# Cross attentions of a two-layer decoder: one score step ahead of the last turn of maxima, one output turn a step later, normalisations placed earlier on VectorE, and copies after transposes shared by two engines

**Trace summary.** One profiled execution on the slowest core, in us unless ns is written; L12 is line 12 of the kernel. 1 busy time (PEld: TensorE's weight loads), 2 busy tenths in 40 slices (PEclk: granted clock), 3 DMA queues, 4 the chain that ended last, 5 costly groups with the idle time before them and its releaser, 6 DMA issues.

```text
span 209.4 us, 3971 instructions; the slowest of 8 cores (208.2 to 209.4 us)
## 1 busy us (share of the span) xinstructions
PE 172.7 (82%) x1484; PEld 100.7 (48%) x1484; DVE 116.9 (56%) x320; ACT 132.5 (63%) x208; POOL 83.5 (40%) x202
## 2 busy tenths in 40 slices
PE   7998989879777999899299996995269999897864
PEld 2375566658366544343057563432035544332643
DVE  0457887763344997653241748551756987621142
ACT  7676687366465497676338397886637388583450
POOL 8038888259960352348504003839200323110000
PEclk9999999999999999999859999799959999999699
DMA  5911000039977000000000000029000000000000
GB/s 136 241 63 13 3 7 4 5 111 260 172 153 214 11 0 3 0 0 5 9 5 0 0 0 0 3 85 142 2 3 0 0 3 2 0 3 0 0 0 25
DMA packets 7298, 8.81 MB, mean 42 GB/s; under 512 B 3401, under 2 KB 5065, under 8 KB 7273
## 3 DMA queue, kind: packets, MB, share of 16 engines
q1 hardware_dynamic: 6137, 5.75, 11.8%
q0 software_dynamic: 992, 2.36, 5.5%
q10 hardware_dynamic: 144, 0.39, 0.7%
HBM read 7.48 MB, written 0.98 MB: 40 GB/s over the span
## 4 chain that ended last, share of the span: by engine, by line
PE 61%; DVE 23%; ACT 9%; issue 5%; DVEq 0%
PE ps L659 11%; DVE mx L1374 7%; PE ps L589 6%; PE ps L616 5%; PE ps L949 3%; ACT probs L1125 3%; PE ps L768 3%; PE ps L811 2%; PE ps L471 2%; PE ps L604 2%; PE ps L623 2%; PE ps L817 2%; PE ps L627 2%; PE ps L696 2%; PE ps L825 1%
## 5 line engine op out<-in xcount | busy, mean ns | idle before, releaser
L1125 ACT ACTIVATE probs<-ps 128x1024 f32<-128x1024 f32 (+1 forms) x48 | 45.7, 954 | 14.5 <-PE ps L637 8.4
L1374 DVE TENSOR_REDUCE mx<-ps 128x1 f32<-128x512 f32 x64 | 40.5, 684 | 10.6 <-PE ps L589 10.5
L589 PE MATMUL ps<-ks_c,qc 128*128 128x512 bf16 x64 | 22.3, 386 | 1.3 <-DVE mx L1374 0.7
L392 POOL CAST nat<-mx 128x4 bf16<-128x4 f32 x16 | 3.2, 201 | 48.5 <-DVE mx L1374 48.5
L659 PE MATMUL ps<-probs,v_c 128*32 128x256 f32 x256 | 19.6, 389 | 1.0 <-ACT probs L1125 0.5
L616 PE MATMUL ps<-qc,ks_c 128*128 128x256 bf16 x128 | 19.3, 273 | 0.0
L1390 DVE RECIPROCAL rden<-ps 128x8 f32<-128x8 f32 x20 | 4.1, 206 | 26.9 <-PE ps L768 26.8
L471 PE MATMUL ps<-mask_qk,identb 128*128 128x512 bf16 x58 | 15.7, 424 | 0.0
L616 PEld LDWEIGHTS ps<-qc,ks_c 128*128 128x128 bf16 x128 | 11.4, 98 | 4.6 <-issue 2.5
L1381 DVE TENSOR_REDUCE mx<-ps 128x2 f32<-128x512 f32 x16 | 11.0, 688 | 3.2 <-PE ps L606 2.5
L659 PE MATMUL ps<-probs,v_a 128*32 128x256 f32 (+1 forms) x192 | 11.2, 352 | 1.6 <-ACT probs L1125 1.5
(11 more groups left out here) (298 smaller groups left out, 396.5 us busy)
## 6 DMA issues: line engine op xcount, KB each, us to landing
chk<-ctx_all SPq DMA_DIRECT2D x1, 1344.0 KB, 16.8
ks_c<-parts_k_c POOLq DMA_DIRECT2D x8, 128.0 KB, 4.7
chk<-x_all SPq DMA_DIRECT2D x1, 1024.0 KB, 9.0
parts_k_c<-parts_ck POOLq DMA_DIRECT2D x2, 384.0 KB, 3.4
f2w<-w_f SPq DMA_DIRECT2D x1, 576.0 KB, 5.2
f1w<-w_f SPq DMA_DIRECT2D x1, 512.0 KB, 7.3
ks_c<-parts_k_c POOLq DMA_DIRECT2D x8, 64.0 KB, 6.6
wa<-w_a ACTq DMA_DIRECT2D x1, 384.0 KB, 5.6
```

Of the source, the lines that this page charges most:

```text
L589: return nc.tensor.matmul(o, pair_of(h)[base:base + n, qt * P:(qt + 1) * P], k_stack[k][base:base + n, h * SC:(h + 1) * SC], start=True, s ...
L1125: nc.scalar.activation(o[:, :, 0:n], slot[:, :, 0:n], ACT.Exp, scale=SCALE, bias=eps_col[:, 2:3] if c.kind == "hyper" else 0.0).then_inc(A ...
L1374: return nc.vector.tensor_reduce(mx[:, f:f + 1], src, AX.X, ALU.max, negate=True)
```

**Timings so far.**

| | us |
|---|---|
| median of 3 runs | 211.46 (211.3 to 211.54) |
| the profiled execution | 211.26 |
| its span on the slowest core (core 3) | 209.4 |
| spans of the 8 cores | 208.2 to 209.4 |
| TensorE busy in that span | 172.7 (82%) |
| ScalarE busy | 132.5 (63%) |
| VectorE busy | 116.9 (56%) |
| GpSimd busy | 83.5 (40%) |
| c0 attention in that span, first fill to last normalisation | about 67 to 101.6 |
| c1 attention in the same way | about 159 to 193.9 |

**Computes.**

```python
x = x + _L0_attn_ref(_layernorm(x), ...)            # "a0": causal, differential, 32 query heads
x = x + _L0_xattn_ref(_layernorm(x), ctx_768, ...)  # "c0": cross attention, 16 heads of 8
x = x + _L0_ffn_ref(_layernorm(x), ...)             # "f1": 128 -> 512 -> 128, binarised weights, gelu
x = x + _L1_attn_ref(_layernorm(x), ...)            # "a1": hyperbolic attention, 16 heads
x = x + _L1_xattn_ref(_layernorm(x), ctx_768, ...)  # "c1": cross attention, then 128 -> 256 -> 128, relu
x = x + _L1_ffn_ref(_layernorm(x), ...)             # "f2": silu(gate) * up, hidden 384

# cross attention, q: (256, 16, 8), k and v: (512, 16, 8)
attn = softmax(einsum('bhqd,bhkd->bhqk', q, k) * scale)
x = einsum('bhqk,bhkd->bqhd', attn, v).reshape(B, Nq, Cq)   # then @ Wo + bo, or the MLP
```

**Patch.** Four things are done. In the cross attentions the normalisation of a group has a lag of 0.2 in place of 0.6 behind its output turn in VectorE's order; the output turn of group 0 has key 25.5001, so its normalisation moves from 26.1 (behind the maximum of fill 26) to 25.7 (ahead of it). The last turn of maxima (unit 7) goes from 35.4 to 35.52, behind step 13 (35.5), and the first two products of group 2 move one step back around it. The output turn of group 1 goes from behind step 12 to behind step 14, and its normalisation with it. In the tails of c0, a1 and c1 and in the norms f1 and f2 tile 0 is transposed into one bank and copied by ScalarE, tile 1 into another and copied by VectorE; in the two norms the transpose of tile 0 waits for `xn` of tile 0 alone. The additions of bias rows in c0 and c1 stand behind VectorE's copy.

```diff
+HALVES = ("f1", "f2")
@@ attention_config
-    c.turn_lag = 0.6
+    c.turn_lag = 0.2 if kind == "cross" else 0.6
@@ turn_key
-    return c.unit_fills * (u + 1) + c.turn_at
+    last = c.kind == "cross" and u == c.units - 1
+    return c.unit_fills * (u + 1) + c.turn_at + (0.12 if last else 0)
@@ product_steps
-            products += [(first + kt, g, (kt,)) for kt in range(c.key_tiles)]
-            turns.append((first + c.key_tiles + (1.5 if g == c.groups - 2 else 0), g))
+            late = {0: 1, 1: 1.1} if g == c.groups - 2 else {}
+            products += [(first + late.get(kt, kt), g, (kt,)) for kt in range(c.key_tiles)]
+            turns.append((first + c.key_tiles + {1: 2, 2: 1.5}.get(g, 0), g))
@@ norm_pe
-                for j in range(TILES):
-                    last = nc.tensor.transpose(bank(7)[:, j * P:(j + 1) * P], x[:, j, :], ident)
-                last.then_inc(N["tp"], 1)
-                pe.wait_ge(N["xT"], n + 1)
+                if k in HALVES:
+                    nc.tensor.transpose(bank(7)[:, 0:P], x[:, 0, :], ident).then_inc(N["tp"], 1)
                     pe.wait_ge(N["xn"], TILES * (n + 1))
+                    nc.tensor.transpose(bank(6)[:, 0:P], x[:, 1, :], ident).then_inc(N["tp"], 1)
+                else:
...
+                pe.wait_ge(N["xT"], turned(k, r)[1])
@@ attention_pe, products
-                            if i >= 2:
+                            if c.kind == "cross" and 1 <= i < c.groups - 1:
+                                pe.wait_ge(A["av_ev"], g0 + i)
+                            elif i >= 2:
                                 pe.wait_ge(A["av_ev"], g0 + i - 1)
@@ tail_pe
+                else:
+                    nc.tensor.transpose(bank(0)[:, 0:P], o_all[:, 0, :], ident).then_inc(T["o_tp"], 1)
+                    nc.tensor.transpose(bank(7)[:, 0:P], o_all[:, 1, :], ident).then_inc(T["o_tp"], 1)
@@ tail_act
-                nc.scalar.activation(oT[:, :], bank(0)[:, 0:S], ACT.Copy).then_inc(T["o_ev"], 1)
+                n = S if k == "a0" else P
+                nc.scalar.activation(oT[:, 0:n], bank(0)[:, 0:n], ACT.Copy).then_inc(T["o_ev"], 1)
@@ norm_dve
+                if k in HALVES:
+                    half_dve(late_norm["tp"], turned(k, 0)[0] + 2, xT, 6, late_norm["xT"])
+
+            def half_dve(turned_, count, x, b, done):
+
+                dve.wait_ge(turned_, count)
+                nc.vector.tensor_copy(x[:, P:S], bank(b)[:, 0:P]).then_inc(done, 1)
@@ vector engine's program
+            half_dve(late_tail["o_tp"], 2, oT, 7, late_tail["o_ev"])
             add_rows(ROW["c0o"])
...
             attention_dve("a1")
+            half_dve(late_tail["o_tp"], 4, oT, 7, late_tail["o_ev"])
...
             attention_dve("c1")
+            half_dve(late_tail["o_tp"], 6, oT, 7, late_tail["o_ev"])
             add_rows(ROW["m2"])
```

More of the change, by code:

```diff
@@ L408, in build_program, with turned @@
         KEY_RUNS = 16 * 2 * len(K_RUNS)
+        def turned(k, r):
+            past = sum(2 if x in HALVES else 1 for x in ("f1", "a1", "c1", "f2")[0:norm[k][1]]) + r
+            return past, past + (2 if k in HALVES else 1)
         def slots_a1(i, first, step=None):
@@ L485, in norm_pe @@
                 else:
+                    pe.wait_ge(N["xn"], TILES * n + (1 if k in HALVES else TILES))
+                    x = x_res if k == "c1" else xn
+                if k in HALVES:
+                    nc.tensor.transpose(bank(7)[:, 0:P], x[:, 0, :], ident).then_inc(N["tp"], 1)
                     pe.wait_ge(N["xn"], TILES * (n + 1))
-                    x = x_res if k == "c1" else xn
-                for j in range(TILES):
-                    last = nc.tensor.transpose(bank(7)[:, j * P:(j + 1) * P], x[:, j, :], ident)
-                last.then_inc(N["tp"], 1)
-                pe.wait_ge(N["xT"], n + 1)
+                    nc.tensor.transpose(bank(6)[:, 0:P], x[:, 1, :], ident).then_inc(N["tp"], 1)
+                else:
+                    for j in range(TILES):
+                        last = nc.tensor.transpose(bank(7)[:, j * P:(j + 1) * P], x[:, j, :], ident)
+                    last.then_inc(N["tp"], 1)
+                pe.wait_ge(N["xT"], turned(k, r)[1])
             def project_a0(r=0):
@@ L778, in tail_pe @@
                 pe.wait_ge(A["o_add"] if k == "a0" else A["o_nrm"], counts(k, r + 1)[2])
-                for j in range(TILES):
-                    last = nc.tensor.transpose(bank(0)[:, j * P:(j + 1) * P], o_all[:, j, :], ident)
-                last.then_inc(T["o_tp"], 1)
+                if k == "a0":
+                    for j in range(TILES):
+                        last = nc.tensor.transpose(bank(0)[:, j * P:(j + 1) * P], o_all[:, j, :], ident)
+                    last.then_inc(T["o_tp"], 1)
+                else:
+                    nc.tensor.transpose(bank(0)[:, 0:P], o_all[:, 0, :], ident).then_inc(T["o_tp"], 1)
+                    nc.tensor.transpose(bank(7)[:, 0:P], o_all[:, 1, :], ident).then_inc(T["o_tp"], 1)
                 if k == "c1":
@@ L786, in tail_pe @@
                 wt = dict(a0=wa0[:, W_A0["proj"]:W_A0["proj"] + D], c0=w_c0[:, D:2 * D], a1=w_h[:, 3, :])[k]
-                pe.wait_ge(T["o_ev"], n + 1)
+                pe.wait_ge(T["o_ev"], n + 1 if k == "a0" else 2 * (n + 1))
                 for j in range(TILES):
@@ L986, in _ @@
             tail_pe("c1")
-            pe.wait_ge(late_tail["o_ev"], 3)
+            pe.wait_ge(late_tail["o_ev"], 6)
             mlp_pe("c1", oT[:, :], w_c1[:, D:D + FHX], w_c1[:, D + FHX:].rearrange("p (t d) -> p t d", d=D), FHX // P)
@@ L1003, in xT_act @@
                 n = base + r
-                act.wait_ge(N["tp"], n + 1)
-                o, i = xT[:, :], bank(7)[:, 0:S]
+                act.wait_ge(N["tp"], turned(k, r)[0] + 1)
+                o, i = (xT[:, 0:P], bank(7)[:, 0:P]) if k in HALVES else (xT[:, :], bank(7)[:, 0:S])
                 if k == "a0":
@@ L1143, in tail_act @@
                 n = base + r
-                act.wait_ge(T["o_tp"], n + 1)
-                nc.scalar.activation(oT[:, :], bank(0)[:, 0:S], ACT.Copy).then_inc(T["o_ev"], 1)
+                act.wait_ge(T["o_tp"], base + r + 1 if k == "a0" else 2 * base + 1)
+                n = S if k == "a0" else P
+                nc.scalar.activation(oT[:, 0:n], bank(0)[:, 0:n], ACT.Copy).then_inc(T["o_ev"], 1)
                 if k == "a0":
-                    act.wait_ge(T["mm"], n + 1)
+                    act.wait_ge(T["mm"], base + r + 1)
                     nc.scalar.activation(y_sb[:, :, :].rearrange("p t d -> p (t d)"), bank(1)[:, 0:S], ACT.Copy)\
```

**Predicted.** TensorE was taken to set the pace in the steady part of a cross attention, ScalarE's exponentials to bound the ends. Lag -2.0, last-step order -0.2, flag +0.8 and copies -0.7 gave -2.1 us: 209.4 us, range 208.4 to 210.5.

**Outcome.** Change in run time: -1.2%.

The changed kernel took 209.13 us (median of 4 runs, 208.07 to 209.36), the kernel before 211.5 us (4 runs, 211.3 to 211.79). The ratio is 0.9877 with a 95% interval of 0.9841 to 0.9914. The forecast was 209.4 us with a range of 208.4 to 210.5. The ratios leave out executions in which the cores of one die took longer at a lower granted clock than the others: one of 209.8 us with the lag alone, and one of 219.62 us with the copies alone.

A forecast was written before the change was run, and what follows sets the result against it.

The forecast's parts named there:

- The first step: Both cross attentions, turn of maxima of unit 5: earlier normalisation of group 0 fits VectorE's idle 0.54 us; 1.0 us off each.
- The second step: Ends of both cross attentions: step 13 ahead of the last turn fills TensorE's wait; 0.15 us off c1, 0.05 off c0.
- The third step: End of c0: later output turn of group 1 delays the flag, so TensorE waits behind step 15; plus 0.8 us.
- The fourth step: Shared copies: norm f2 minus 0.3 us (hidden transpose, shorter copy); norm f1 and the three tails minus 0.1 each.
- The sum: Whole kernel: -2.0 - 0.2 + 0.8 - 0.7 = -2.1 us, or 209.4 us.
- The strongest way to end slower: Normalisation ahead of fill 26's maximum delays VectorE, the 1.0 us merely moves, flag costs 1.3 us: about 212.0 us.

**Why the prediction was right: the mechanism of every large term, with several sizes off.**

**The main cause.** In each cross attention TensorE used to stand in front of the turn of maxima of unit 5, because bank 7 also held the output turn of group 0, and VectorE normalised that output only behind the maximum of fill 26, a fill that TensorE issued later than the output turn. A smaller lag in VectorE's order puts the normalisation ahead of that maximum. With this one number changed alone the kernel took 209.93 us beside 211.2 (ratio 0.9922, interval 0.9893 to 0.9952), and the two stretches from the first fill to the turn of unit 6 lost 0.90 us (c0) and 1.19 us (c1), in the whole change to a hundredth the same. That is 2.1 us of the 2.8 us that the parts lose together (2.1 for the normalisations' lag, 0.0 for the new order of the last steps, 0.7 for the shared copies). The mean span of the eight cores fell by as much: by 2.1 us with the lag alone (208.39 to 206.29) and by 2.9 us in the whole change (to 205.54), over the executions that the ratios use.

**The first step, 1.0 us off in each cross attention because the normalisation fits in VectorE's idle 0.54 us:** right, and 2.0 forecast for 2.1 measured. The size in c1 is 0.2 larger than the idle time of 1.03 us which the trace of the kernel before showed. An idle time is counted from the modelled end of the matmuls ahead of it, here fills of 0.60 us, and without a wait the turn starts 0.44 us behind their start, ahead of that end. From start to start, the fills and the turn stood 1.64 us apart and now stand 0.44 apart. In c0 it is 0.1 smaller, since there VectorE has one operation more in the same place, in both kernels, a reduction of 0.41 us for the flag (`both`):

```profile
85.73 0.41 DVE L1445 TENSOR_REDUCE both<-sq 128x2 f32<-128x256 f32 x1
...
86.52 0.66 PE L602 MATMUL ps<-ks_c,qc 128*128 128x512 bf16 x2
86.66 0.20 DVE L1417 RECIPROCAL rden<-ps 128x8 f32<-128x8 f32 x1
86.89 0.23 DVE L1431 TENSOR_TENSOR o_all<-ps,rden 128x64 f32<-128x64 f32 x1
...
87.26 0.27 PE L726 MATMUL ps<-identb,nat 128*128 128x128 bf16 x2
```

(Timeline of the changed kernel, c0 on core 3.) The turn comes 0.74 us behind the fills and not 0.44, as it still waits for the normalisation, which still waits for VectorE: it starts at 86.66, behind the reduction and the maximum of fill 25, though its input, an output turn of 85.58 to 86.02, was there before. The Trainium skill, page "PSUM — Partial Sum Buffer", section "Engine vs sequencer instructions", says that the queues of ScalarE, VectorE and GpSimd are strict first in, first out. By that rule an operation's place in the order is part of its dependencies, and these rows agree.

**The second step, step 13 ahead of the last turn gives 0.15 us in c1 and 0.05 in c0:** the mechanism is right and both sizes are too small. With the new order alone the last stretch of c1 lost 0.46 us, three times the forecast. Two things add up, as c1 on core 1 of the changed kernel shows:

```profile
183.12 1.03 ACT L1144 ACTIVATE probs<-ps 128x1024 f32<-128x1024 f32 x1
...
184.44 0.38 ACT L1135 ACTIVATE qc<-ps 128x256 bf16<-128x256 f32 x1 [0.30 <-PE ps L726]
184.73 1.93 ACT L1144 ACTIVATE probs<-ps 128x1024 f32<-128x1024 f32 x2
...
186.89 1.02 ACT L1144 ACTIVATE probs<-ps 128x1024 f32<-128x1024 f32 x1 [0.23 <-PE ps L629]
```

And the same place of the kernel before, core 3:

```profile
184.70 1.03 ACT L1125 ACTIVATE probs<-ps 128x1024 f32<-128x1024 f32 x1
...
186.07 0.60 PE L616 MATMUL ps<-qc,ks_c 128*128 128x256 bf16 x4
186.26 0.39 ACT L1116 ACTIVATE qc<-ps 128x256 bf16<-128x256 f32 x1 [0.54 <-PE ps L713]
...
186.70 3.25 ACT L1125 ACTIVATE probs<-ps 128x1024 f32<-128x1024 f32 x3
```

The copy of the maxima comes 1.32 us behind exponential 12 and not 1.56, which is 0.24, and nearly the forecast. But exponential 13 then starts 0.29 us behind that copy and not 0.44, another 0.15. Before, it started when its scores were done (step 13 runs from 186.07 to 186.67); now step 13 stands ahead of the turn, and the scores are there before the copy. The forecast had a size for the shorter wait only, and none for an input that is already there. The rest, 0.07, lies within the last three exponentials (3.25 us from the first start to the last end before, 3.18 now) and isn't explained. In c0 the gain is hidden by the flag; with the flag computed first, c0's last stretch is 0.45 us shorter than before (10.79 beside 11.24), where 0.05 was forecast.

**The third step, the later output turn of group 1 delays the flag in c0 and costs 0.8 us:** right. TensorE's idle time behind step 15 went from 0.35 to 1.60 us. Counted from the start of step 15 on core 3, the flag was ready 0.06 us behind it before and is ready 1.31 us behind it now, 1.25 later; from there to the next matmul it is 0.91 us in both (96.07 to 96.98 and 96.95 to 97.86). With the flag computed ahead of the normalisation in the otherwise changed kernel, that stretch of c0 fell from 11.71 to 10.79 us, so the price is 0.92 us. Together with the gain of 0.45, the new order costs 0.47 us in c0, and in all it is worth nothing: alone, it took 211.25 us beside 211.2 (ratio 1.0013, interval 0.9992 to 1.0034).

**The fourth step, 0.3 us in norm f2 and 0.1 in norm f1 and in each tail, for the shared copies:** 0.7 forecast, and 0.7 found, but not in the places that were forecast. It was 0.09 in the tails of c1 and of a1, 0.19 in f2 and 0.31 in f1; the tail of c0 was not separated. The copies alone took 210.52 us beside 211.2 (ratio 0.9970, interval 0.9955 to 0.9985). In f2 the copy starts 0.42 us behind the end of `xn` and not 0.53, so 0.11 of the transposes is hidden, where half of 0.44 was forecast, and the copy itself gives 0.09. In f1 the forecast counted the copy and left out two things. The transpose of tile 0 is hidden there too; and ScalarE loads the table of its next function behind its copy, and that function (`hid`) waits for the load. Norm f1 on core 0 of the kernel before, and then of the kernel with the shared copies alone:

```profile
108.01 0.49 DVE L1266 BATCH_NORM_STATS2 bn<-x_res 128x6 f32<-128x128 f32 x2
...
111.30 1.28 ACT L1159 ACT_TABLE_LOAD   x1
...
112.59 1.21 ACT L1159 ACTIVATE hid<-ps,cols 128x256 f32<-128x256 f32 x3
```

```profile
107.46 0.49 DVE L1282 BATCH_NORM_STATS2 bn<-x_res 128x6 f32<-128x128 f32 x2
...
110.43 1.28 ACT L1175 ACT_TABLE_LOAD   x1
...
111.72 1.57 ACT L1175 ACTIVATE hid<-ps,cols 128x256 f32<-128x256 f32 x4
```

From the start of the norm to the table load it was 3.29 us and is 2.97, to `hid` 4.58 and 4.26: 0.32 us both, which is what f1 lost (8.08 to 7.76 on these cores), while the matmul behind the copies starts only 0.10 us earlier (3.32 and 3.22).

**The sum:** 2.1 us forecast, 2.8 in the parts, 2.4 in the medians of the kernel (211.5 to 209.13). The missed terms are the order's, -0.20 + 0.80 = +0.60 us forecast for 0.0 measured; the sums for the lag and for the copies are off by 0.1 at most. That the time came within 0.3 us of the forecast is in part luck: the parts gained 0.7 us more than forecast, and the slowest core did not show all of it, because a lower clock in the tail of c1 cost it more in the changed kernel than before (the last section). The strongest way to end slower, that the wait only moves, did not happen: with the lag alone the stretches behind the wait kept their length (11.24 us in c0 and 11.12 in c1).

**What to carry to other kernels.**

Where an engine runs a fixed order, look for idle time of the bottleneck engine that ends with a short operation of another engine, and then look at what stands ahead of that short operation in its own order. If it is an operation that waits for work which the bottleneck engine issues later, put the short operation one place earlier. Here this cost nothing, as VectorE was idle there for 0.54 us and the normalisation takes 0.47; it took the whole wait away in c1, and left 0.30 us of it in c0, where another operation stands ahead. Before an operation is moved later, list all that stands behind it in its engine's order: here a flag of five small operations hung on a normalisation, and gave back 0.92 us in one attention, all that the new order gained in both (0.45 and 0.46). And a copy that is shared by two engines also frees the first of them earlier: where that engine has a table load or another long operation behind its copy, look there for the gain.

**What the runs showed of the hardware.**

With the same work ahead of it, one core of the changed kernel falls to the half clock in the tail of c1 and another doesn't. Windows of the changed kernel (columns: stretch, its length, TensorE busy with instructions, granted clock, DMA share, GB/s), core 1 and then core 3:

```profile
190.00:193.00 3.00, 1.55 (x13) 0.98 0.00 0
193.00:194.00 1.00, 1.00 (x3) 0.50 0.00 0
...
196.00:197.00 1.00, 1.00 (x8) 0.86 0.00 0
```

```profile
189.00:192.00 3.00, 1.55 (x17) 1.00 0.00 0
...
193.00:194.00 1.00, 0.88 (x6) 1.00 0.00 0
```

TensorE was busy for 1.55 of 3 us on both before. Core 1 then had a granted clock of 0.50 (1.2 GHz) and needed 5.36 us for the tail, core 3 kept 1.00 (2.4 GHz) and needed 4.04. Two of eight cores did this in the changed kernel and two in the kernel before (5.42 and 5.44 us), and they are the slowest cores of each. What it costs the metric differs: before, the slowest core had 209.4 us and the slowest of the six without this drop 208.8; in the changed kernel these are 207.1 and 205.2. So in the profiled executions the drop costs 0.6 us before and 1.9 behind the change, and hides part of the gain. Why a core drops there and another doesn't isn't shown. The Trainium skill, page "TensorE: Matmul & The Clock Gate", section "What's actually happening", names two states of this gate, half and full rate. The rows agree, as 0.86 and 0.98 stand only where the clock changes within the stretch.

Cores differ in the same way behind c0, where TensorE stands still for about 3.6 us ahead of the tail and then runs at the lower clock. In the changed kernel the windows of core 3 show 0.57 from 108 to 109 us and 1.00 behind it, those of core 1 still 0.50 from 108 to 110 and 0.77 in the next two. f1 took 7.12 us on core 3 and 7.82 on core 1. So the medians of f1, 7.13 for the whole change and 7.76 for the copies alone, belong to different clocks, and only cores with the same clock compare. Where it was still low at the transposes, f1 took 8.08 us before and 7.76 with the copies alone, 0.32 less. Where it was back before the transposes, f1 took 7.58 before (core 2) and 7.13 with the copies alone (cores 3 and 4), 0.45 less. Of the 0.94 us which f1 lost in the median core, 0.3 to 0.5 is the copies'. The rest came with the clock. Whether the change brought that about isn't shown; with the lag alone four of eight cores had 7.6 too.
